# Cross attention: high and low parts of the turned probabilities taken 1024 wide from two bank pairs, scores in one bank pair, context and x transfers moved

## The chip, the cores and the metric

The kernel runs on one core of one Trainium2 chip. The metric is the device time of one execution in microseconds; the kernel before takes 2705.68 us in the median of 3 runs (2704.47 to 2709.49). A profile of one more execution is at hand. In its rows PE is TensorE's matmuls, PEld its weight loads, DVE is VectorE, ACT is ScalarE, POOL is GpSimd and SP is SyncE, the engine that issues most transfers; a q behind a name is the engine's queue.

## The reference, cut to what matters

The model has four residual steps on x, of shape (2, 512, 1024). The change lies in the third and at its two borders (the experts ahead of it, the fp8 MLP behind it).

```python
def xattn(q, k, v, mask):                       # q: layernorm(x); k and v: the context, (2, 1024, 256)
    xq = q.reshape(b, s, 8, 4, 32)              # 8 groups, 4 heads each: 32 heads of 32
    xk, xv = k.reshape(b, t, 8, 32), v.reshape(b, t, 8, 32)
    scores = einsum('bsgrd,btgd->bgrst', xq, xk) / sqrt(32) + mask
    probs = softmax(scores, axis=-1)
    return einsum('bgrst,btgd->bsgrd', probs, xv).reshape(b, s, 1024)

x = x + tanh(g_ffn[0]) * experts(layernorm(x))          # top 2 of 8 experts
x = x + tanh(g_xattn[1]) * xattn(layernorm(x), context, context, mask)
x = x + tanh(g_ffn[1]) * fp8_mlp(layernorm(x))
```

## The kernel before, in words

x lives in SBUF as eight tiles of 128 rows (four for each of the two batch elements). Products with full precision are made of float32r parts: a value is split into a high part (ScalarE's rounded copy) and a low part (VectorE's difference), and TensorE multiplies the parts.

Cross attention goes through 256 steps: tile n of 8, head h of 32, w = 32 n + h counted within a batch element. Every engine has its own program, written out by hand, which it goes through in order; semaphores alone couple them. The letters of the text stand for these pieces of one head:

- **S**, `scores` (L1250): two matmuls of 512 columns into a pair of PSUM banks, 0 and 1 or 2 and 3 in turn.
- **M**, `mask_max` (L1354), VectorE: mask and running minimum, from PSUM to SBUF, 1024 wide.
- **E**, `probs` (L1155), ScalarE: the exponential with its sum, SBUF to SBUF.
- **T**, `turn_probs` (L1262): eight 128 by 128 transposes of the probabilities, four into bank 4, four into bank 5.
- **H**, `high_probs` (L1165), ScalarE: the high part of the turned probabilities, 512 wide from each of banks 4 and 5.
- **L**, `low_probs` (L1363), VectorE: the low part, 512 wide from each bank. It frees the bank for the next T.
- **PV**, `pv` (L1279): the product with the values, for two heads at once, in two halves of eight matmuls, PV0 and PV1. PV0 waits for the L of both heads.
- **OB**, `turn_back` (L1289): the outputs of two heads turned back (ScalarE copies them out of and into PSUM at L1172 and L1184).

The loops run with a lag of three: in step w TensorE issues S(w), T(w-3) and one half of a PV, VectorE M(w) and L(w-3), ScalarE H(w-3) and E(w-1). PV0 of heads 2q and 2q+1 comes in step 2q+5, which is odd, with OB behind it; PV1 comes in step 2q+6. So TensorE's program for two steps is

```
odd step:  S  T  PV0  OB
even step: S  T  PV1
```

With heads 6, 13, 20 and 27 of a tile, while there is a next tile, TensorE also turns eight heads of the next tile's queries (`queries`, L1236), behind S and in the same bank pairs as the scores, and VectorE copies them out (L1343), between M and L.

Before the loop of each batch element comes `keys`: eight blocks of the context are copied and split by ScalarE (L1134, L1135) and VectorE (L1327, L1328), turned by TensorE (L1224) and copied out by both (L1143, L1337). The context blocks pass through two buffers. SyncE loads them (L1090), a block when the low part of the block two before it is done; the first one is loaded when all the experts' matmuls are done.

Between experts and attention VectorE does `keys`, then for each tile of x waits for the two results that GpSimd gathers from HBM (L1598), adds them (L1818) and takes the statistics (L1822), then copies the first queries. Behind the attention the whole of x is written to HBM (L1923), at the start of the MLP's stage, ahead of the MLP's first weights (L1929) on SyncE's queue; the MLP's first use of the weights is L2147. Between two stages all engines meet in a barrier.

Of the kernel before, what the change touches and what calls it, by code (L numbers as in the profile page):

```python
# [18 lines left out]
P = 128  # L19
B, S, D = 2, 512, 1024  # L20
TB = S // P
# [1011 lines left out]
def cross_attention(k):  # L1033
# [26 lines left out]
    k.tail_at = r.at  # L1060
    rk = k.Region(q_at)
    ks = [rk.take(f"a_ks{j}", [P, G1, 4, HD1], F32R) for j in range(2)]

    s_in = sem("a_mask_loaded")
    s_ctx = [sem(f"a_context_loaded{j}") for j in range(2)]
# [3 lines left out]
    s_S, s_m, s_p, s_t4, s_t5, s_h4, s_h5, s_c4, s_c5, s_pv, s_ot, s_ob, s_ri, s_on, s_add = [  # L1069
        sem(n) for n in ("a_scores a_masked a_probs a_bank4_written a_bank5_written a_bank4_hi a_bank5_hi a_bank4_copied "  # L1070
                         "a_bank5_copied a_pv a_outputs_copied a_outputs_turned a_sums_inverted a_outputs_normed "
                         "a_added").split()]
    s_nst = sem("a_next_stats")
# [5 lines left out]
    use_q = lambda n, g: n * (NH1 + QG) + (QH - 1) * (g + 1) + g + QG if n >= 0 else g  # L1079
    use_s = lambda n, h: n * (NH1 + QG) + h + (min(h // (QH - 1), QG) if n + 1 < NT else 0) + QG  # L1080
# [4 lines left out]

    def sync(sp):
        for n in range(B * KT1):
            if n >= 2:
                sp.wait_ge(s_kl, n - 1)
            sp.dma_start(ctx[n % 2][:], a["ctx"][n]).then_inc(s_ctx[n % 2], 16)  # L1090
            if n == KT1 - 1:
                sp.wait_ge(k.s_expert_added, 4)
                sp.dma_start(mask[:], a["mask"]).then_inc(s_in, 16)
# [30 lines left out]
    def scalar(act):  # L1124
        act.preload_act_table_set("exp_and_others")
        def keys(b):
            for t in range(KT1):
                n = b * KT1 + t
                act.wait_ge(s_ctx[t % 2], 16 * (n // 2 + 1))
# [4 lines left out]
                act.activation(V[:, t, :, 0, :], ctx[t % 2][:], ACT.Copy)  # L1134
                act.activation(ks[t % 2][:, :, 0:2, :], bc(ctx[t % 2][:], 2, 2), ACT.Copy).then_inc(s_kh, 1)  # L1135
                if t >= 1:
                    copy(b, t - 1)
# [8 lines left out]
        def queries(n):  # L1146
            act.wait_ge(s_qn, n + 1)
            if n >= 1:
                act.wait_ge(s_S, use_q(n - 2, QG - 1) + 1)
            act.activation(qs[:, :, 0:4:2, :], bc(qn[:], 2, 2), ACT.Copy).then_inc(s_qh, 1)  # L1150

        def probs(w):
            n, h = place(w)
            act.wait_ge(s_m, use_s(n, h) + 1)
# [3 lines left out]
        def high_probs(w):  # L1158
# [49 lines left out]
    def tensor(pe):  # L1208
        pe.wait_ge(k.s_expert_relu, NS)

        def keys(b):
            for t in range(KT1):
                n = b * KT1 + t
                pe.wait_ge(s_kl, n + 1)
                for half in range(2):
# [4 lines left out]
                    if t == 0 and half == 0 and b:  # L1220
                        pe.wait_ge(s_m, use_s(b * TB - 1, NH1 - 1) + 1)
# [6 lines left out]
        def queries(n, g):  # L1228

            u = use_q(n - 1, g)  # L1230
            if g == 0:
                pe.wait_ge(s_ql, n + 1)
            if u >= 2:
                pe.wait_ge(s_m, u - 1)
            for c in range(QH):
                ins = pe.transpose(bank[2 * (u % 2) + c // 4][:, c % 4 * P:c % 4 * P + P].bitcast(F32R),  # L1236
                                   qs[:, QH * g + c].rearrange("p t d -> p (t d)"), k.identr[:])
            ins.then_inc(s_S, 1)

        def scores(w):  # L1240
            n, h = place(w)
            u = use_s(n, h)
            if h == 0:
                pe.wait_ge(s_m, use_q(n - 1, QG - 1) + 1)
# [3 lines left out]
            pe.wait_ge(s_m, u - 1)  # L1248
            for half in range(2):
                ins = pe.matmul(bank[2 * (u % 2) + half], qT[n % 2][:, h, :], kT[:, h // REP, 512 * half:512 * half + 512],  # L1250
# [64 lines left out]
    def vector(dve):  # L1315
# [7 lines left out]
        def keys(b):  # L1323
            for t in range(KT1):
                n = b * KT1 + t
                dve.wait_ge(s_kh, n + 1)
                dve.tensor_tensor(V[:, t, :, 1, :], ctx[t % 2][:], V[:, t, :, 0, :].bitcast(F32), ALU.subtract)  # L1327
                dve.tensor_tensor(ks[t % 2][:, :, 2:4, :], bc(ctx[t % 2][:], 2, 2), ks[t % 2][:, :, 0:2, :].bitcast(F32),  # L1328
# [11 lines left out]
        def queries(n, g):  # L1340
            u = use_q(n - 1, g)
            dve.wait_ge(s_S, u + 1)
            dve.tensor_copy(qT[n % 2][:, QH * g:QH * g + QH, :],  # L1343
                            k.psum[:, 2 * (u % 2):2 * (u % 2) + 2, :].bitcast(F32R).rearrange("p b (h q) -> p (b h) q", q=P)
                            ).then_inc(s_m, 1)

        def mask_max(w):
            n, h = place(w)
            u = use_s(n, h)
            dve.wait_ge(s_S, u + 1)  # L1350
            if w >= NPB:
                dve.wait_ge(s_t5, w - NPB + 1)
            sc = k.psum[:, 2 * (u % 2):2 * (u % 2) + 2, :].rearrange("p b q -> p (b q)")
            dve.tensor_tensor_reduce(Pb[:, w % NPB, :], sc, mask[:, n % TB], -1.0, 3e38, ALU.add, ALU.min,  # L1354
                                     smin[:, n % 2, h:h + 1]).then_inc(s_m, 1)
# [954 lines left out]
```

## Time and profile before

| what | value |
|---|---|
| median of 3 runs | 2705.68 us |
| the profiled execution: its own time, and its span | 2710.15 us, 2708.4 us |
| busy share of the span: PE, PEld, DVE, ACT, POOL | 86%, 68%, 76%, 67%, 9% |
| busy in the stretch 1300 to 1400 us (attention): PE, PEld, DVE, ACT | 97.68, 84.77, 92.05, 89.15 us of 100 |
| TensorE's granted clock in that stretch | 1.00 |
| H, 512 wide (L1165), 512 of them | 277.4 us, 593 ns each |
| L, 512 wide (L1363), 512 of them | 328.6 us, 683 ns each |
| M, 1024 wide (L1354), 256 of them | 310.5 us, 1214 ns each |

The span is the time from the first to the last instruction on the core, and the execution's own time is 1.75 us more. A busy time counts an instruction from its start to its visible end; neighbours on one engine overlap by some tens of nanoseconds, so the distance from start to start is what an engine really spends. For TensorE the ends are modelled, and its busy share overstates how full it is.

### The profile page before, as it was taken

To read this page: it belongs to the slowest core of one execution; us is meant where nothing else is said; L and a number is where in the kernel's file an instruction comes from. 1 tells how busy PE (TensorE), PEld (TensorE's weight loads), DVE (VectorE), ACT (ScalarE), POOL (GpSimd) and SP (SyncE) were. 2 spreads that over 40 slices of the span, in tenths; PEclk is the share of its full clock that TensorE was granted. 3 is DMA by queue.
4 is the path that set the end of the run, shared out by engine and by line. 5 is a ranking of instruction groups with operands and counts; after the bars stand their busy time and mean duration, and the time that the engine had idled before them with its cause. 6 is when DMAs were issued, how large, how long until landed. Compare 5 with 4: busy or idle time off the path is not lost. (4 is left out here: it accounts for less than half of the span.)

```text
span 2708.4 us, 37723 instructions
## 1 busy us (share of the span) xinstructions
PE 2334.9 (86%) x12950; PEld 1849.1 (68%) x12950; DVE 2058.5 (76%) x3555; ACT 1825.7 (67%) x4187; POOL 238.5 (9%) x231
## 2 busy tenths in 40 slices
PE   6998889865399992899998999994289999999998
PEld 4665666632277772688887888883267778778777
DVE  4556666654488876899997999995987889888875
ACT  3566565642277762698887888895876767767754
POOL 1111111121200003010000101001300000000000
PEclk7689787767699995899998999997589999999999
DMA  8000000000665624000000000002000000000003
GB/s 314 1 1 1 1 1 1 1 0 2 250 224 181 216 100 182 1 1 1 1 1 13 1 1 1 1 2 78 8 24 20 20 20 24 20 20 24 20 8 125
DMA packets 33809, 129.67 MB, mean 48 GB/s; under 512 B 5354, under 2 KB 7427, under 8 KB 28948
## 3 DMA queue, kind: packets, MB, share of 16 engines
q1 hardware_dynamic: 29012, 110.48, 11.6%
q0 software_dynamic: 4608, 16.78, 1.6%
q8 instruction: 105, 1.72, 0.3%
q14 instruction: 84, 0.69, 0.1%
HBM read 161.33 MB, written 40.89 MB: 75 GB/s over the span
## 5 line engine op out<-in xcount | busy, mean ns | idle before, releaser
L1354 DVE CUSTOM_DVE_ANT_0 a_probs<-psum,mask 128x1024 f32<-128x1024 f32 x256 | 310.5, 1214 | 54.0 <-PE psum L1250 53.9
L1363 DVE TENSOR_TENSOR a_PT_lo<-psum,a_PT_hi 128x512 fp32r<-128x512 f32 x512 | 328.6, 683 | 14.4 <-ACT a_PT_hi L1165 14.3
L1165 ACT ACTIVATE a_PT_hi<-psum 128x512 fp32r<-128x512 f32 x512 | 277.4, 593 | 84.1 <-PE psum L1262 83.9
L1155 ACT ACTIVATE a_probs<-a_probs,a_smin 128x1024 f32<-128x1024 f32 x256 | 294.6, 1151 | 27.5 <-DVE a_smin L1354 27.5
L1262 PE MATMUL psum<-ident,a_probs 128*128 128x128 f32 x2048 | 277.8, 278 | 17.2 <-DVE a_PT_lo L1363 16.8
L1262 PEld LDWEIGHTS psum<-ident,a_probs 128*128 128x128 f32 x2048 | 234.0, 142 | 67.0 <-issue 34.9
L1279 PE MATMUL psum<-a_PT_hi,a_V 128*64 128x256 f32 x1024 | 278.3, 300 | 1.4 <-DVE a_PT_lo L1363 1.4
L1806 DVE TENSOR_TENSOR We_lo<-We_raw,We_hi 128x2048 fp32r<-128x2048 f32 x92 | 209.8, 2292 | 60.0 <-ACT We_hi L1640 59.9
L1279 PE MATMUL psum<-a_PT_lo,a_V 128*32 128x256 f32 x1024 | 236.3, 280 | 0.0
L1640 ACT ACTIVATE We_hi<-We_raw 128x2048 fp32r<-128x2048 f32 x92 | 176.1, 1918 | 78.1 <-PE psum L1709 54.8
L1963 ACT ACTIVATE f_v<-f_raw,f_inv 128x128 f32<-128x128 bf16 x512 | 156.1, 390 | 54.8 <-PE psum L2075 37.9
L1250 PE MATMUL psum<-a_kT,a_qT 128*128 128x512 f32 x512 | 178.5, 432 | 7.1 <-DVE a_qT L1343 5.0
L2123 PE MATMUL psum<-f_W1T_hi,f_DT_hi 128*128 128x512 f32 x448 | 180.5, 403 | 3.5 <-DVE f_DT_lo L2212 3.5
L2091 PE MATMUL psum<-f_W0T_hi,f_XT_hi 128*128 128x512 f32 x448 | 180.6, 403 | 0.0
L2123 PE MATMUL psum<-f_W1T_hi,f_DT_lo 128*128 128x512 f32 x448 | 175.1, 391 | 0.0
L2091 PE MATMUL psum<-f_W0T_lo,f_XT_hi 128*128 128x512 f32 x448 | 174.9, 390 | 0.0
L2091 PE MATMUL psum<-f_W0T_hi,f_XT_lo 128*128 128x512 f32 x448 | 174.8, 390 | 0.0
L2123 PE MATMUL psum<-f_W1T_lo,f_DT_hi 128*128 128x512 f32 x448 | 174.8, 390 | 0.0
L2075 PE MATMUL psum<-ident,f_v 128*128 128x128 f32 x512 | 79.9, 307 | 95.8 <-ACT f_v L1970 95.8
L1970 ACT ACTIVATE f_v<-f_v,f_scale 128x128 f32<-128x128 f32 x512 | 156.3, 392 | 0.0
L1707 PE MATMUL psum<-We_hi,e_HT_hi 128*128 128x512 f32 x368 | 149.0, 405 | 0.0
L1279 PEld LDWEIGHTS psum<-a_PT_hi,a_V 128*64 128x64 f32 x1024 | 138.7, 135 | 8.7 <-DVE a_PT_lo L1363 1.8
(296 smaller groups left out, 5268.8 us busy)
## 6 DMA issues: line engine op xcount, KB each, us to landing
We_raw<-in_we SPq DMA_DIRECT2D x92, 1024.0 KB
f_raw<-in_w SPq DMA_DIRECT2D x56, 256.0 KB, 2.6
e_hs<-e_slots SPq DMA_DIRECT2D x23, 512.0 KB, 3.4
e_results<-e_y SPq DMA_DIRECT2D x23, 512.0 KB, 2.6
X<-in_x SPq DMA_DIRECT2D x8, 512.0 KB, 8.3
out_x<-X SPq DMA_DIRECT2D x1, 4096.0 KB, 12.7
f_x<-out_x SPq DMA_DIRECT2D x8, 512.0 KB, 7.0
out_x<-f_x SPq DMA_DIRECT2D x8, 512.0 KB, 2.7
```

What stands on the lines that cost most here:

```text
L1155: act.activation(Pb[:, w % NPB, :], Pb[:, w % NPB, :], ACT.Exp, scale=-1.0, bias=smin[:, n % 2, h:h + 1], accum_out=rsum[:, n % 2, h:h + 1 ...
L1165: act.activation(PTh[j][:, 4 * half:4 * half + 4, h % 2, :], bank[4 + half].rearrange("p (c q) -> p c q", q=P), ACT.Copy).then_inc(done, 1)
L1250: ins = pe.matmul(bank[2 * (u % 2) + half], qT[n % 2][:, h, :], kT[:, h // REP, 512 * half:512 * half + 512], start=True, stop=True)
L1262: ins = pe.transpose(bank[4 + half][:, c * P:c * P + P], Pb[:, w % NPB, cols], k.ident[:])
L1279: ins = pe.matmul(dst, vals, pt[q % 2][:, c].rearrange("p e q -> p (e q)"), start=c == 0 and pt is PTh, stop=last and pt is PTh)
L1354: dve.tensor_tensor_reduce(Pb[:, w % NPB, :], sc, mask[:, n % TB], -1.0, 3e38, ALU.add, ALU.min, smin[:, n % 2, h:h + 1]).then_inc(s_m, 1)
L1363: dve.tensor_tensor(PTl[j][:, c, h % 2, :], bank[4 + half].rearrange("p (c q) -> p c q", q=P), PTh[j][:, c, h % 2, :].bitcast(F32), ALU.su ...
L1640: act.activation(Wh[(j * NU + u) % RING][:], raw[:, 2 * u:2 * u + 2, :], ACT.Copy).then_inc(s_whi, 1)
L1806: dve.tensor_tensor(Wl[g % RING][:], raw[:, 2 * u:2 * u + 2, :], Wh[g % RING][:].bitcast(F32), ALU.subtract).then_inc(s_wlo, 1)
L1970: ins = act.activation(v[i % 2][:, c, :], v[i % 2][:, c, :], ACT.Copy, scale=sc[:, i % 4, c:c + 1])
L2091: pe.matmul(bank[t % 4], x[:, t, kc, :], w[:, kc, :], start=i == 0, stop=False)
L2123: ins = pe.matmul(o, DT[t % 2][x][:, c, :], W1[w][:, c, cols], start=i == 0 and f > 0, stop=i == len(steps) - 1)
```

## The change

The turned probabilities get two pairs of banks, 2 and 3 or 4 and 5, which T and the turned queries use in turn (`turn_of` counts them, `pair` names the banks). T writes all eight transposes with no wait between the halves, and waits only for the pair's use before last. H and L become one instruction each, 1024 wide, over a pair. The scores keep a single pair, 0 and 1, so S(w) waits for M(w-1), where it waited for the use before last. PV0 waits for the L of both heads as before.

The first eight context blocks get buffers of their own (`a_first_ctx`, over the later place of one query buffer), and SyncE loads all of them in the last expert tile, when a quarter of its matmuls is done, ahead of the last three stores of expert results. The mask's load comes ahead of the second element's first context blocks. Each tile of x is written to HBM within the attention, as soon as its last half is added, and SyncE waits for all these writes at the attention's end; the MLP's stage begins with its weights.

```diff
     def sync(sp):
-        for n in range(B * KT1):
-            if n >= 2:
+        sp.wait_ge(k.s_expert_added, 4)
+        sp.dma_start(mask[:], a["mask"]).then_inc(s_in, 16)
+        for n in range(KT1, B * KT1):
+            if n >= KT1 + 2:
                 sp.wait_ge(s_kl, n - 1)
             sp.dma_start(ctx[n % 2][:], a["ctx"][n]).then_inc(s_ctx[n % 2], 16)
...
+        for n in range(NT):
+            sp.wait_ge(s_add, 2 * n + 2)
+            sp.dma_start(k.outv[:, n, :], X[:, n]).then_inc(s_spill, 16)
+        sp.wait_ge(s_spill, 16 * NT)
+
+    def first_context(sp):
+        for n in range(KT1):
+            sp.dma_start(ctx0[n][:], a["ctx"][n]).then_inc(s_ctx0, 16)
...
         def high_probs(w):
...
-            for half, turned, done in ((0, s_t4, s_h4), (1, s_t5, s_h5)):
-                act.wait_ge(turned, w + 1)
-                act.activation(PTh[j][:, 4 * half:4 * half + 4, h % 2, :], bank[4 + half].rearrange("p (c q) -> p c q", q=P),
-                               ACT.Copy).then_inc(done, 1)
+            u = turn_of["probs", w]
+            act.wait_ge(s_tt, u + 1)
+            act.activation(PTh[j][:, :, h % 2, :], pair(u).rearrange("p b (c q) -> p (b c) q", q=P), ACT.Copy).then_inc(s_th, 1)
...
         def scores(w):
...
-            pe.wait_ge(s_m, u - 1)
+            if w:
+                pe.wait_ge(s_m, w)
...
         def turn_probs(w):
-            n, h = place(w)
+            u = turn_of["probs", w]
             pe.wait_ge(s_p, w + 1)
-            for half in range(2):
-                if w >= 1:
-                    pe.wait_ge(s_c5 if half else s_c4, w)
-                for c in range(4):
-                    cols = slice((4 * half + c) * P, (4 * half + c + 1) * P)
-                    ins = pe.transpose(bank[4 + half][:, c * P:c * P + P], Pb[:, w % NPB, cols], k.ident[:])
-                ins.then_inc(s_t5 if half else s_t4, 1)
+            pe.wait_ge(s_tc, u - 1)
+            for c in range(KT1):
+                ins = pe.transpose(pair(u)[:, c // 4, c % 4 * P:c % 4 * P + P], Pb[:, w % NPB, c * P:c * P + P], k.ident[:])
+            ins.then_inc(s_tt, 1)
...
             if part == 0:
-                pe.wait_ge(s_c4, 2 * q + 2)
-                pe.wait_ge(s_c5, 2 * q + 2)
+                pe.wait_ge(s_tc, turn_of["probs", 2 * q + 1] + 1)
...
         def low_probs(w):
...
-            for half, high, done in ((0, s_h4, s_c4), (1, s_h5, s_c5)):
-                dve.wait_ge(high, w + 1)
-                c = slice(4 * half, 4 * half + 4)
-                dve.tensor_tensor(PTl[j][:, c, h % 2, :], bank[4 + half].rearrange("p (c q) -> p c q", q=P),
-                                  PTh[j][:, c, h % 2, :].bitcast(F32), ALU.subtract).then_inc(done, 1)
+            u = turn_of["probs", w]
+            dve.wait_ge(s_th, w + 1)
+            dve.tensor_tensor(PTl[j][:, :, h % 2, :], pair(u).rearrange("p b (c q) -> p (b c) q", q=P),
+                              PTh[j][:, :, h % 2, :].bitcast(F32), ALU.subtract).then_inc(s_tc, 1)
...
                 weights(j, e, sp.value_load(other_owner[0:1, j:j + 1], min_val=0, max_val=1) if j else None)
+            sp.wait_ge(s_ht, 2 * NS)
+            sp.wait_ge(s_used, NU * (NS - 1) + 1)
+            nxt.first_context(sp)
             for j in range(NS - 3, NS):
                 store(j)
-            sp.wait_ge(s_used, NS * NU)
             nxt.sync(sp)
...
         @block.sync
         def _(sp):
-            sp.dma_start(k.outv, X[:]).then_inc(s_spill, 16)
             sp.dma_start(b1[:], a["b1"]).then_inc(s_b, 16)
```

TensorE's instructions stand in the same order in both kernels; its waits alone differ. On ScalarE, in two steps in the middle of a tile (`a_probs` is E, `a_PT_hi` H, `a_OT` and `a_out` the outputs of two heads), before:

```order
L1155 ACTIVATE a_probs,a_rsum<-a_probs,a_smin 128x1024
L1184 ACTIVATE a_out<-psum,a_rinv 128x32 x2
L1165 ACTIVATE a_PT_hi_7268<-psum 128x4x128 x2
L1155 ACTIVATE a_probs,a_rsum<-a_probs,a_smin 128x1024
L1172 ACTIVATE a_OT_7279<-psum 64x256
L1165 ACTIVATE a_PT_hi_7267<-psum 128x4x128 x2
```

On ScalarE at the same place, now:

```order
L1179 ACTIVATE a_probs,a_rsum<-a_probs,a_smin 128x1024
L1207 ACTIVATE a_out<-psum,a_rinv 128x32 x2
L1189 ACTIVATE a_PT_hi_7268<-psum 128x8x128
L1179 ACTIVATE a_probs,a_rsum<-a_probs,a_smin 128x1024
L1195 ACTIVATE a_OT_7279<-psum 64x256
L1189 ACTIVATE a_PT_hi_7267<-psum 128x8x128
```

The place of H among the others is the same; its two instructions of four blocks have become one of eight, and VectorE's L changes in the same way.

On SyncE, from the last expert stores (`e_results`) to the attention's first loads, before:

```order
L1555 DMA e_results<-e_y_7240 128x1024
L1555 DMA e_results<-e_y_7238 128x1024
L1555 DMA e_results<-e_y_7239 128x1024
L1090 DMA a_ctx_7271<-in_ctx 128x256
L1090 DMA a_ctx_7272<-in_ctx 128x256
```

On SyncE at the same place, now (the last three of the eight new context loads stand first):

```order
L1114 DMA a_first_ctx_7292<-in_ctx 128x256
L1114 DMA a_first_ctx_7293<-in_ctx 128x256
L1114 DMA a_first_ctx_7294<-in_ctx 128x256
L1571 DMA e_results<-e_y_7240 128x1024
L1571 DMA e_results<-e_y_7238 128x1024
L1571 DMA e_results<-e_y_7239 128x1024
L1101 DMA mask<-in_mask 128x4096
```

The first eight context loads have moved ahead of the last three stores, and the mask ahead of the context of the second batch element.

On SyncE, from the second element's last context block to the MLP's first weights (`f_raw`; `f_bias` is a small bias), before:

```order
L1090 DMA a_ctx_7272<-in_ctx 128x256
L1529 UNCONDITIONAL_BRANCH
L1921 UNCONDITIONAL_BRANCH
L1923 DMA out_x<-X 128x8x1024
L1924 DMA f_bias_23554<-in_b 1x1024
L1929 DMA f_raw_23539<-in_w 128x1024
```

On SyncE at the same place, now:

```order
L1105 DMA a_ctx_7272<-in_ctx 128x256
L1109 DMA out_x<-X 128x1024 x8
L1545 UNCONDITIONAL_BRANCH
L1939 UNCONDITIONAL_BRANCH
L1941 DMA f_bias_22166<-in_b 1x1024
L1946 DMA f_raw_22151<-in_w 128x1024
```

The write of x has moved from behind the stage's border to ahead of it, in eight parts.

## Rows read from the trace of the kernel before

**Rows 1.** Timeline, all engines: start, length (us), engine, line, operation; idle in brackets.

```profile
1339.06 0.73 PE L1250 MATMUL psum<-a_kT,a_qT 128*128 128x512 f32 x2
...
1339.63 1.03 PE L1262 MATMUL psum<-ident,a_probs 128*128 128x128 f32 x8
1339.83 1.22 DVE L1354 CUSTOM_DVE_ANT_0 a_probs<-psum,mask 128x1024 f32<-128x1024 f32 x1 [0.51 <-PE psum L1250]
1340.27 1.09 ACT L1165 ACTIVATE a_PT_hi<-psum 128x512 fp32r<-128x512 f32 x2 [0.50 <-PE psum L1262]
...
1340.98 1.28 DVE L1363 TENSOR_TENSOR a_PT_lo<-psum,a_PT_hi 128x512 fp32r<-128x512 f32 x2
...
1341.43 0.63 PE L1250 MATMUL psum<-a_kT,a_qT 128*128 128x512 f32 x2
1341.78 0.95 PEld L1262 LDWEIGHTS psum<-ident,a_probs 128*128 128x128 f32 x8 [0.16 <-issue]
...
1342.73 0.36 PE L1279 MATMUL psum<-a_PT_hi,a_V 128*64 128x256 f32 x1
...
1343.84 0.63 PE L1289 MATMUL psum<-a_back,a_OT 64*128 64x32 f32 x4
...
1344.40 0.72 PE L1250 MATMUL psum<-a_kT,a_qT 128*128 128x512 f32 x2
```

**Rows 2.** Groups by line: busy us, mean ns, idle before; two 1024-wide copies from PSUM.

```profile
L1343 DVE CAST a_qT<-psum 128x1024 fp32r<-128x1024 f32 x32 | 38.8, 1215 | 3.0 <-PE psum L1236 3.0
...
L1627 ACT ACTIVATE e_y<-psum 128x1024 f32<-128x1024 f32 x23 | 23.2, 1007 | 11.5 <-PE psum L1709 11.5
```

**Rows 3.** Timeline of the attention's last steps: the last L, and the PV0 behind it.

```profile
1850.31 1.29 DVE L1363 TENSOR_TENSOR a_PT_lo<-psum,a_PT_hi 128x512 fp32r<-128x512 f32 x2 [1.11 <-ACT a_PT_hi L1165]
...
1851.70 0.30 PE L1279 MATMUL psum<-a_PT_hi,a_V 128*64 128x256 f32 x1 [0.69 <-DVE a_PT_lo L1363]
```

**Rows 4.** Timeline of VectorE: M at both ends of two steps with a query.

```profile
1330.45 1.20 DVE L1354 CUSTOM_DVE_ANT_0 a_probs<-psum,mask 128x1024 f32<-128x1024 f32 x1
...
1336.91 1.21 DVE L1354 CUSTOM_DVE_ANT_0 a_probs<-psum,mask 128x1024 f32<-128x1024 f32 x1
```

**Rows 5.** Timeline of TensorE in the first steps: S of heads 2 and 3, first T.

```profile
1094.68 2.37 PE L1250 MATMUL psum<-a_kT,a_qT 128*128 128x512 f32 x4 [0.58 <-DVE a_smin L1354]
1096.85 1.91 PE L1262 MATMUL psum<-ident,a_probs 128*128 128x128 f32 x8
```

**Rows 6.** Timeline of SyncE, ScalarE and VectorE between experts and attention.

```profile
1002.12 19.29 SPq L1555 DMA_DIRECT2D e_results<-e_y  x3
...
1024.38 0.42 ACT L1134 ACTIVATE a_V<-a_ctx 128x256 fp32r<-128x256 f32 x1 [2.01 <-DMA a_ctx<-in_ctx]
...
1051.46 2.60 DVE L1818 SCALAR_TENSOR_TENSOR X<-e_got,e_half,X 128x1024 f32<-128x1024 f32 x2
```

**Rows 7.** Waits between 1019 and 1110 us: total, times, longest.

```profile
ACT a_V L1134 <- DMA a_ctx<-in_ctx: 14.4, 6, 4.0
```

**Rows 8.** The tile of the gathered results: issues (ns, first and last start), landing.

```profile
L1598 POOL DMA_INDIRECT e_got<-e_results,e_sloti x16: 937/958/1564, 1024.8 to 1063.2; - x16
...
DMA to landing us min/median/max: 4.5/6.8/9.0
```

**Rows 9.** Timeline between attention and MLP.

```profile
1857.43 1.29 DVE L1370 BATCH_NORM_STATS2 stats<-X 128x6 f32<-128x512 f32 x2 [5.76 <-POOL X L1113]
...
1861.61 0.40 SPq L1923 DMA_DIRECT2D out_x<-X  x1
...
1862.59 1.81 SPq L1929 DMA_DIRECT2D f_raw<-in_w  x2
1874.99 1.22 DVE L2147 TENSOR_REDUCE f_amax<-f_raw 128x8 f32<-128x1024 bf16 x1 [16.03 <-DMA f_raw<-in_w]
```

**Rows 10.** Transfer issues of the whole run: queue, count, KB each, median us to landing.

```profile
f_raw<-in_w SPq DMA_DIRECT2D x56, 256.0 KB, 2.6
...
out_x<-f_x SPq DMA_DIRECT2D x8, 512.0 KB, 2.7
```

More of the change, by code:

```diff
@@ L1060, in cross_attention @@
     k.tail_at = r.at
+    rc = k.Region(q_at + NH1 * P * 4)
+    ctx0 = [rc.take(f"a_first_ctx{j}", [P, G1, HD1], F32) for j in range(KT1)]
+    ctx_of = lambda n: ctx0[n] if n < KT1 else ctx[n % 2]
     rk = k.Region(q_at)
@@ L1068, in cross_attention @@
                          "a_q_hi a_q_lo").split()]
[L1069 to L1073, printed above, removed]
+    s_S, s_m, s_p, s_tt, s_th, s_tc, s_pv, s_ot, s_ob, s_ri, s_on, s_add = [
+        sem(n) for n in ("a_scores a_masked a_probs a_turned a_turned_hi a_turned_copied a_pv a_outputs_copied "
+                         "a_outputs_turned a_sums_inverted a_outputs_normed a_added").split()]
+    s_nst, s_spill = sem("a_next_stats"), sem("x_spilled")
     s_mv, s_ve, s_rs = sem("a_meanvar"), sem("a_var_plus_eps"), sem("a_rstd")
@@ L1084, in cross_attention @@
     has_query = lambda n, h: h % (QH - 1) == QH - 2 and h // (QH - 1) < QG and n + 1 < NT
+    turn_of = {("queries", 0, g): g for g in range(QG)}
+    for b in range(B):
+        for step in range(W + LAG):
+            if step < W and has_query(*place(b * W + step)):
+                n, h = place(b * W + step)
+                turn_of["queries", n + 1, h // (QH - 1)] = len(turn_of)
+            if step >= LAG:
+                turn_of["probs", b * W + step - LAG] = len(turn_of)
+    pair = lambda u: k.psum[:, 2 + 2 * (u % 2):4 + 2 * (u % 2), :]
     def sync(sp):
-        for n in range(B * KT1):
-            if n >= 2:
+        sp.wait_ge(k.s_expert_added, 4)
+        sp.dma_start(mask[:], a["mask"]).then_inc(s_in, 16)
+        for n in range(KT1, B * KT1):
+            if n >= KT1 + 2:
                 sp.wait_ge(s_kl, n - 1)
             sp.dma_start(ctx[n % 2][:], a["ctx"][n]).then_inc(s_ctx[n % 2], 16)
-            if n == KT1 - 1:
-                sp.wait_ge(k.s_expert_added, 4)
-                sp.dma_start(mask[:], a["mask"]).then_inc(s_in, 16)
+        for n in range(NT):
[5 more added lines that the diff above has]
+            sp.dma_start(ctx0[n][:], a["ctx"][n]).then_inc(s_ctx0, 16)
     def rstd(pool, lo, hi, step):
@@ L1128, in keys @@
                 n = b * KT1 + t
-                act.wait_ge(s_ctx[t % 2], 16 * (n // 2 + 1))
+                if n < KT1:
+                    act.wait_ge(s_ctx0, 16 * KT1)
+                else:
+                    act.wait_ge(s_ctx[t % 2], 16 * (t // 2 + 1))
                 if t == 0 and b:
@@ L1220, in keys @@
                     if t == 0 and half == 0 and b:
-                        pe.wait_ge(s_m, use_s(b * TB - 1, NH1 - 1) + 1)
+                        pe.wait_ge(s_m, b * W)
+                        pe.wait_ge(s_tc, turn_of["probs", b * W - 1] + 1)
                     for c in range(4):
@@ L1233, in queries @@
             if u >= 2:
-                pe.wait_ge(s_m, u - 1)
+                pe.wait_ge(s_tc, u - 1)
             for c in range(QH):
-                ins = pe.transpose(bank[2 * (u % 2) + c // 4][:, c % 4 * P:c % 4 * P + P].bitcast(F32R),
+                ins = pe.transpose(pair(u)[:, c // 4, c % 4 * P:c % 4 * P + P].bitcast(F32R),
                                    qs[:, QH * g + c].rearrange("p t d -> p (t d)"), k.identr[:])
-            ins.then_inc(s_S, 1)
+            ins.then_inc(s_tt, 1)
         def scores(w):
             n, h = place(w)
-            u = use_s(n, h)
             if h == 0:
-                pe.wait_ge(s_m, use_q(n - 1, QG - 1) + 1)
+                pe.wait_ge(s_tc, turn_of["queries", n, QG - 1] + 1)
                 if n % TB == 0:
@@ L1247, in scores @@
                     pe.wait_ge(s_kcv, (n // TB + 1) * KT1)
-            pe.wait_ge(s_m, u - 1)
+            if w:
+                pe.wait_ge(s_m, w)
             for half in range(2):
-                ins = pe.matmul(bank[2 * (u % 2) + half], qT[n % 2][:, h, :], kT[:, h // REP, 512 * half:512 * half + 512],
+                ins = pe.matmul(bank[half], qT[n % 2][:, h, :], kT[:, h // REP, 512 * half:512 * half + 512],
                                 start=True, stop=True)
@@ L1340, in queries @@
         def queries(n, g):
-            u = use_q(n - 1, g)
-            dve.wait_ge(s_S, u + 1)
+            u = turn_of["queries", n, g]
+            dve.wait_ge(s_tt, u + 1)
             dve.tensor_copy(qT[n % 2][:, QH * g:QH * g + QH, :],
-                            k.psum[:, 2 * (u % 2):2 * (u % 2) + 2, :].bitcast(F32R).rearrange("p b (h q) -> p (b h) q", q=P)
-                            ).then_inc(s_m, 1)
+                            pair(u).bitcast(F32R).rearrange("p b (h q) -> p (b h) q", q=P)).then_inc(s_tc, 1)
         def mask_max(w):
             n, h = place(w)
-            u = use_s(n, h)
-            dve.wait_ge(s_S, u + 1)
+            dve.wait_ge(s_S, w + 1)
             if w >= NPB:
[L1352 to L1355, printed above, removed]
+                dve.wait_ge(s_tt, turn_of["probs", w - NPB] + 1)
+            dve.tensor_tensor_reduce(Pb[:, w % NPB, :], k.psum[:, 0:2, :].rearrange("p b q -> p (b q)"), mask[:, n % TB],
+                                     -1.0, 3e38, ALU.add, ALU.min, smin[:, n % 2, h:h + 1]).then_inc(s_m, 1)
         def low_probs(w):
```

26 lines of the change are left out of this document (12 added, 14 removed).

## The prediction, made before the changed kernel was run

> **What bounds the kernel now.** I read the page's busy shares first, then a stretch of the timeline, since the shares alone mislead: in the attention TensorE looks full, but so, nearly, do VectorE and ScalarE, and none of this says whom they wait for. The timeline does. In the middle of a tile the S of an even step starts at 1339.06 and that of the next even step at 1344.40 [rows 1], so a pair of steps takes 5.34 us. In it TensorE goes from piece to piece, and the only gap that matters is 0.16 us ahead of a T. VectorE waits 0.51 us for an S and ScalarE 0.50 us for a T. So TensorE's program sets the pace, by a small margin over something else: a chain through three engines that comes back to the same place in each pair. S of the even step, T behind it, H, L, then PV0 of the odd step (it needs both heads' L, and the second of these was made in the step just before), OB, and the next even S. Its times [rows 1]: T from 1339.63 to 1340.66, H from 1340.27 to 1341.36, L from 1340.98 to 1342.26, PV0 at 1342.73. From the end of an L to the matmul that waits for it pass 0.10 us (1851.60 to 1851.70 [rows 3]). So the chain is ready at 1342.36, and 0.37 us is all the cover it has. It is that short because H and L work by halves: H starts while T's second half runs, L while H's second half does.
>
> At the two borders transfers are in the way. ScalarE waits 14.4 us in all for context blocks [rows 7], and the MLP's first weights keep VectorE idle for 16.03 us [rows 9].
>
> **The change, part by part.** *H and L 1024 wide.* No row of before shows them, so they are priced by the nearest: a copy of 1024 from two banks takes ScalarE 1.007 us and VectorE 1.215 us [rows 2]. In the chain, H can now start only when all of T is done: 1340.66, and 0.04 for the hand-off (an S ends at 1339.79 and its M starts at 1339.83 [rows 1]), so 1340.70. H ends at 1341.71, L runs from 1341.75 to 1342.96 (M is over by 1341.05 and not in its way), and PV0 starts 0.10 later, at 1343.06: 0.33 us later than now. All that follows, 1.11 us to OB and 0.56 to the even S, is TensorE's own and stays. The pair goes from 5.34 to 5.67 us, since the next T hangs on that S. There are 128 pairs; 28 of them have a query (four in each tile but the last). A query in an odd step gives PV0 cover; one in an even step makes the chain and TensorE's program longer by the same, and now such a pair takes 6.46 us [rows 4], 1.12 more than others, more than the chain will add. I put these 28 at nothing, at most 0.1 us each. The other 100 give 100 x 0.33 = +33 us. With 0.05 us of doubt on H and on L the bounds are 0.23 and 0.43 a pair: +23 to +46 us with the query pairs. That ScalarE and VectorE spend less in all is worth nothing here, as both wait.
>
> The trace shows VectorE and ScalarE idle by half a microsecond in each pair [rows 1]. The Trainium skill (Perfetto Trace Analysis, Optimizing Scalar/DVE Operations) says to group operations into larger ones where the engine is saturated, and to break them up where it is not and makes other engines wait. By its first half one would count what a wide L saves against two narrow ones, 1.28 less 1.215 us in each of 256 steps, as a gain of 17 us, and come to 2673 us; by its second half the change goes the wrong way, which is what the chain above says.
>
> *T without waits inside.* The gap of 0.16 us goes, but the chain sets the pace then: worth nothing (what it is worth if the chain is not late is in the first rival).
>
> *Scores in one pair of banks.* S(w) now waits for M(w-1). In mid-tile, M of the even step ends at 1341.05 and TensorE reaches the odd S at 1341.43 [rows 1]: 0.38 us of cover, of which the hand-off takes some 0.1. M of the odd step comes behind L, from 1342.96 to 1344.2, and the next even S is due at 1344.73: 0.5 us of cover. So nothing there. At a batch's first steps there is no PV to cover it. S of heads 2 and 3 take 2.37 us together there [rows 5], so some 1.1 us each, and S and M in turn take 1.1 + 1.22 and two hand-offs, 2.4 us. S of head 1 would start at 1094.68, where that of head 2 stands now, that of head 3 4.8 us later, and the first T at 1100.6 and not at 1096.85: 3.7 us. A part of it comes back, as the next T no longer waits for an L. I take +3.5 for the first and +2.5 for the second element, and +0.5 for the later end of the last H and L of each: +7 us (4 to 9).
>
> *Context ahead of the attention.* SyncE loads eight blocks when a quarter of the last expert tile is done, so with three quarters of a tile's matmuls still ahead of the last store, which is out by 1021.4 (the last of three [rows 6]). Behind its new wait stand the last three stores; the first two become later, but only the gathers wait for them, and these wait for the third anyway. Then ScalarE's first copy no longer waits 2.01 us, nor the later ones, 14.4 us in all [rows 6, 7]. Behind these waits it would in places wait for TensorE's turned blocks, so I take 13.5 (12 to 14.4). Late next would be the gathered results, which VectorE needs at 1051.46 - 13.5 = 1038.0: the first gathers go out from 1024.8, some 1.3 us apart, and land in at most 9.0 us [rows 8], by 1036. Cover 2 us; later tiles need 4 us of VectorE and two gathers each. GpSimd's wait for the first tile's statistics moves with VectorE. So -13.5 us.
>
> *x written within the attention.* Seven of the eight writes lie beside matmuls, with the transfer engines idle. SyncE issues them behind the context loads and waits for the last, which goes out when the last sum is done, 1857.43, and takes 2.7 us [rows 9, 10]: 1860.1, 1.4 us later than VectorE's last statistics end now (1858.72). The border follows by up to 1.4 us, at some 1862.8. The first weights go out 0.5 us after it (now 0.98, with the write of x ahead) and land in 2.6 us [rows 10]: 1865.9, against 1874.99. That is -9 us (-10 to -7).
>
> **Sum.** +33 + 7 - 13.5 - 9 = +17.5 us. The profiled execution's 2710.15 us become 2727.7; it lies 4.5 us above the median of the runs, within their spread, and on the median the forecast is 2705.7 + 17.5 = 2723.2 us. With all bounds: 23 + 4 - 24.4 = +3 to 46 + 9 - 19 = +36 us, 2709 to 2742.
>
> **The rivals.** *1. The chain stays under cover, and the kernel gets faster.* It decides at H + L: if the two together take no more than 2.22 - 0.33 = 1.89 us, PV0 is not late, TensorE's program sets the pace without its gap, and a pair takes between 5.18 and 5.34, say 5.26. Then -0.08 x 128 = -10, + 7 - 22.5: -25 us, 2680. For it: two other lines gave the prices. Against it: both read PSUM at the same width. 0.12.
>
> *2. The chain costs half.* H and L come out between the two, 0.17 us a pair: +17 + 7 - 22.5 = +1, 2707 us. 0.10.
>
> *3. The border does not give its gain.* The gathered results are late, or the context lands late behind the expert stores; of 13.5 only the first 2 us come: +29, 2735. Against it: the landing times above. 0.07.
>
> *4. The one pair of score banks holds up TensorE.* If M comes 0.4 us later than worked out, the odd S waits some 0.2 us in each pair: +26 more, 2749. Against it is the cover of 0.38 and 0.5 us. 0.06. Matmul groups that take turns on different banks, so that one is emptied while the next is filled, are what the Trainium skill (Perfetto Trace Analysis, Optimizing Tensor Performance, Matmuls) asks for; by that rule this rival would be the likeliest, and by the rows its turns are covered.
>
> **How the numbers follow.** The forecast has 0.65, with its own range 2709 to 2742. What a measurement can tell from no change is 0.2%, 5.4 us. Faster by more: rival 1 and a little of rival 2, 0.14. Within it: most of rival 2 and the low end of the forecast, 0.10. Slower: the rest, 0.76. The range that should hold 8 in 10 is 2704 to 2740: it leaves out rivals 1 and 4 and the forecast's far end.
>
> **What would show it.** In the profile after: H near 1.0 us and L near 1.2 us; even S to even S 5.67 us in mid-tile, with PV0 waiting for L and a gap of about 0.3 us on TensorE ahead of it; VectorE waiting for H in each step; TensorE's first S waiting for M; ScalarE's copies of the context without waits for transfers, and the first add of gathered results some 13 us sooner; the MLP's first maximum about 3 us after the weights' issue, not 12. The prediction is wrong if PV0 does not wait, if H and L differ much from 1.0 and 1.2 us, or if VectorE waits for gathers.

## The result, and the profile after

The changed kernel takes 2726.15 us in the median of 4 runs (2722.62 to 2728.28), the kernel before, run beside it, 2705.93 us (2704.47 to 2709.49). The ratio is 1.0087, with a 95% interval of 1.0069 to 1.0105: slower by 20.2 us between the medians (the interval stands for 19 to 28), where 17.5 were forecast. The profiled execution takes 2728.28 us (span 2726.6), 18.1 us more than that of before.

The loop lost more than the borders gained. In the groups of the page by line (busy us, mean ns, idle of the engine ahead of them), the rows that answer to [rows 2] are these:

```profile
L1379 DVE TENSOR_TENSOR a_PT_lo<-psum,a_PT_hi 128x1024 fp32r<-128x1024 f32 x256 | 312.9, 1222 | 92.5 <-ACT a_PT_hi L1189 92.1
L1189 ACT ACTIVATE a_PT_hi<-psum 128x1024 fp32r<-128x1024 f32 x256 | 262.8, 1026 | 132.4 <-PE psum L1283 132.4
...
L1299 PEld LDWEIGHTS psum<-a_PT_hi,a_V 128*64 128x64 f32 x1024 | 138.2, 135 | 50.1 <-DVE a_PT_lo L1379 43.1
```

H takes 1026 ns and L 1222 ns. The last columns are the chain, read backwards: TensorE's PV idles for L, VectorE's L for H, ScalarE's H for T. How the wait comes about is seen in the timeline of one pair, which answers to [rows 1]:

```profile
1398.23 0.73 PE L1274 MATMUL psum<-a_kT,a_qT 128*128 128x512 f32 x2
...
1398.80 1.03 PE L1283 MATMUL psum<-ident,a_probs 128*128 128x128 f32 x8
...
1399.87 1.03 ACT L1189 ACTIVATE a_PT_hi<-psum 128x1024 fp32r<-128x1024 f32 x1 [0.78 <-PE psum L1283]
...
1400.93 1.22 DVE L1379 TENSOR_TENSOR a_PT_lo<-psum,a_PT_hi 128x1024 fp32r<-128x1024 f32 x1 [0.70 <-ACT a_PT_hi L1189]
1401.08 1.03 PE L1283 MATMUL psum<-ident,a_probs 128*128 128x128 f32 x8
...
1402.21 0.13 PEld L1299 LDWEIGHTS psum<-a_PT_hi,a_V 128*64 128x64 f32 x1 [0.34 <-DVE a_PT_lo L1379]
...
1403.85 0.73 PE L1274 MATMUL psum<-a_kT,a_qT 128*128 128x512 f32 x2
```

T of the even step ends at 1399.83, H starts 0.04 us later, L follows H, and PV0 starts 0.06 us after L's end, at 1402.21, after 0.34 us of idle. From T's end to PV0 pass 2.38 us, where it was 2.07 [rows 1]. The next even S is at 1403.85, so the pair takes 5.62 us against 5.34.

At the start border, the timeline of SyncE, ScalarE and VectorE (for [rows 6]) shows the context in place and the first gathered result added at 1039.62, not at 1051.46:

```profile
1013.35 4.52 SPq L1114 DMA_DIRECT2D a_first_ctx<-in_ctx  x8
1017.91 4.92 SPq L1571 DMA_DIRECT2D e_results<-e_y  x3
...
1023.80 0.42 ACT L1158 ACTIVATE a_V<-a_first_ctx 128x256 fp32r<-128x256 f32 x1
...
1039.62 2.60 DVE L1836 SCALAR_TENSOR_TENSOR X<-e_got,e_half,X 128x1024 f32<-128x1024 f32 x2
```

All that lies ahead of the change is later in this execution: the last of the experts' matmuls stands at 1021.04, before at 1019.62. In the timeline of TensorE, before and after:

```profile
1019.62 0.39 PE L1709 MATMUL psum<-We_hi,e_HT_lo 128*128 128x512 f32 x1
```

```profile
1021.04 0.39 PE L1727 MATMUL psum<-We_hi,e_HT_lo 128*128 128x512 f32 x1
```

From it to the first add pass 18.58 us instead of 31.84, so the gain is 13.26 us.

At the end border (for [rows 9]) the last write of x goes out with the last statistics, and the weights behind the barrier no longer stand behind a write:

```profile
1884.96 0.33 SPq L1109 DMA_DIRECT2D out_x<-X  x1
1884.96 1.29 DVE L1386 BATCH_NORM_STATS2 stats<-X 128x6 f32<-128x512 f32 x2 [5.76 <-POOL X L1134]
...
1889.29 0.31 SPq L1941 DMA_DIRECT2D f_bias<-in_b  x1
1889.65 13.41 SPq L1946 DMA_DIRECT2D f_raw<-in_w  x4
1893.06 1.22 DVE L2163 TENSOR_REDUCE f_amax<-f_raw 128x8 f32<-128x1024 bf16 x1 [6.57 <-DMA f_raw<-in_w]
```

From the start of the last statistics to the first maximum of the weights pass 8.10 us instead of 17.56 [rows 9]: 9.46 us gained.

### The profile page after: what moved, and what is told of

Read it like the earlier page. It is cut to its first block and busy times, and to the rows that moved or that the text cites. A ratio compares the mean times of both kernels' runs of the same rounds, so it can differ in the third digit from the quotient of the medians.

```text
span 2726.6 us, 37218 instructions
## 1 busy us (share of the span) xinstructions
PE 2356.7 (86%) x12950; PEld 1857.7 (68%) x12950; DVE 2053.4 (75%) x3299; ACT 1812.4 (66%) x3931; POOL 238.4 (9%) x231
## 5 line engine op out<-in xcount | busy, mean ns | idle before, releaser
L1379 DVE TENSOR_TENSOR a_PT_lo<-psum,a_PT_hi 128x1024 fp32r<-128x1024 f32 x256 | 312.9, 1222 | 92.5 <-ACT a_PT_hi L1189 92.1
L1189 ACT ACTIVATE a_PT_hi<-psum 128x1024 fp32r<-128x1024 f32 x256 | 262.8, 1026 | 132.4 <-PE psum L1283 132.4
L1283 PE MATMUL psum<-ident,a_probs 128*128 128x128 f32 x2048 | 269.9, 275 | 9.4 <-DVE a_PT_lo L1379 6.4
L1283 PEld LDWEIGHTS psum<-ident,a_probs 128*128 128x128 f32 x2048 | 239.4, 142 | 43.6 <-ACT a_probs L1179 13.5
L1299 PEld LDWEIGHTS psum<-a_PT_hi,a_V 128*64 128x64 f32 x1024 | 138.2, 135 | 50.1 <-DVE a_PT_lo L1379 43.1
```

The source lines that it names most:

```text
L1189: act.activation(PTh[j][:, :, h % 2, :], pair(u).rearrange("p b (c q) -> p (b c) q", q=P), ACT.Copy).then_inc(s_th, 1)
L1283: ins = pe.transpose(pair(u)[:, c // 4, c % 4 * P:c % 4 * P + P], Pb[:, w % NPB, c * P:c * P + P], k.ident[:])
L1299: ins = pe.matmul(dst, vals, pt[q % 2][:, c].rearrange("p e q -> p (e q)"), start=c == 0 and pt is PTh, stop=last and pt is PTh)
L1379: dve.tensor_tensor(PTl[j][:, :, h % 2, :], pair(u).rearrange("p b (c q) -> p (b c) q", q=P), PTh[j][:, :, h % 2, :].bitcast(F32), ALU.sub ...
```

## The experiments

My theory: the loop is slower because the wide H and L lengthen the chain T, H, L, PV0 past the work that TensorE has beside it. The rivals: the one pair of score banks does it (S waits for M); each wide instruction costs its share by itself; the moved transfers disturb the loop. Each result below is the difference from the kernel before, run beside it on the same chip, with its 95% interval. The table at the end has the distances read from VectorE's timeline: the pair, the time from the M of step 8 to that of step 127 (both elements added), and that from step 0 to step 8.

**e1: H and L by halves again.** Banks and transfers stay as changed.

```diff
-            act.wait_ge(s_tt, u + 1)
-            act.activation(PTh[j][:, :, h % 2, :], pair(u).rearrange("p b (c q) -> p (b c) q", q=P), ACT.Copy).then_inc(s_th, 1)
+            for half, turned, count, done in ((0, s_t1, w + 1, s_h1), (1, s_tt, u + 1, s_th)):
+                act.wait_ge(turned, count)
+                act.activation(PTh[j][:, 4 * half:4 * half + 4, h % 2, :],
+                               pair(u)[:, half].rearrange("p (c q) -> p c q", q=P), ACT.Copy).then_inc(done, 1)
...
             for c in range(KT1):
...
+                if c == 3:
+                    ins.then_inc(s_t1, 1)
```

(The second part is in `turn_probs`. L likewise, in two halves that wait for s_h1 and s_th.)

> The changed kernel with H and L cut in two again, each half 512 wide and H's first half waiting for the first four transposes of T only; one pair of score banks and two pairs of turned banks stay. Chain theory (the loop is slower because the wide H and L make PV0 late): in the changed kernel's pair, T of the odd step at 1401.08 and a distance of 0.79 from T to the PV behind it (1398.80 to 1399.59) would let PV0 go at 1401.87; it goes at 1402.21. With halves L is done 1.70 us after the even T's end as before, so by 1401.53, and PV0 is not late: the pair falls by 0.34 to 5.28 us, 100 pairs give -34, and the kernel takes some 2692 us (2685 to 2700). Score-bank theory (S waiting for M is what slows the loop): pair stays at 5.6 us and the time at 2726 or a little above.

Measured: 2674.17 us against 2701.51, -27.3 us (-32 to -25), where the 2692 expected stand for -14 on 2705.9. The score banks are as changed, and the loss is gone: that rival falls. In the view of waits between 1100 and 1800 us (total us, times, longest), TensorE's loads for PV waited for L 90 times in the changed kernel and wait 7 times here; first the changed kernel, then this one:

```profile
PEld psum L1299 <- DVE a_PT_lo L1379: 35.5, 90, 1.7
```

```profile
PEld psum L1304 <- DVE a_PT_lo L1386: 5.3, 7, 0.9
```

The gain on the changed kernel is larger than expected: from M 8 to M 127 it is 40.8 us and not 34, and 3.5 us more come back between M 0 and M 8. Of the loop's part, the 26 pairs with a query give 12.6 us, where nothing was expected of them. In the changed kernel's timeline, an odd step with a query looks so:

```profile
1351.54 1.23 DVE L1371 CUSTOM_DVE_ANT_0 a_probs<-psum,mask 128x1024 f32<-128x1024 f32 x1
...
1353.14 0.63 PE L1274 MATMUL psum<-a_kT,a_qT 128*128 128x512 f32 x2
...
1353.47 1.22 DVE L1379 TENSOR_TENSOR a_PT_lo<-psum,a_PT_hi 128x1024 fp32r<-128x1024 f32 x1 [0.70 <-ACT a_PT_hi L1189]
1353.61 0.79 PE L1260 MATMUL psum<-identr,a_qs 128*128 128x128 f32 x8
...
1354.84 1.06 PE L1283 MATMUL psum<-ident,a_probs 128*128 128x128 f32 x8 [0.44 <-DVE a_PT_lo L1379]
...
1358.20 1.22 DVE L1371 CUSTOM_DVE_ANT_0 a_probs<-psum,mask 128x1024 f32<-128x1024 f32 x1
```

The query takes one of the two pairs of turned banks, so the T behind it needs the pair that the T of the step before still holds, and waits for that one's L: the same L for which PV0 would wait, but now T stands behind it too, and T's 0.8 us no longer covers anything. From M to M such a pair takes 6.66 us (1351.54 to 1358.20), against 5.95 in the timeline of the kernel before:

```profile
1350.49 1.23 DVE L1354 CUSTOM_DVE_ANT_0 a_probs<-psum,mask 128x1024 f32<-128x1024 f32 x1 [0.50 <-PE psum L1250]
...
1352.56 0.80 PE L1236 MATMUL psum<-identr,a_qs 128*128 128x128 f32 x8
...
1356.44 1.22 DVE L1354 CUSTOM_DVE_ANT_0 a_probs<-psum,mask 128x1024 f32<-128x1024 f32 x1
```

With halves (e1) the T of such a step does not wait:

```profile
1337.79 0.80 PE L1263 MATMUL psum<-identr,a_qs 128*128 128x128 f32 x8
...
1338.42 1.06 PE L1286 MATMUL psum<-ident,a_probs 128*128 128x128 f32 x8
```

**e2: the changed loop alone**, with the context loads and the write of x as before (their lines put back).

> The changed attention alone: context loads and the write of x as before. Chain theory: +30 us for the pairs and +9.5 for fills and tails, nothing from the borders: 2705.9 + 39.5 = 2745 us (2741 to 2750). If a part of the loss belongs to the moved transfers (context loads or x writes that share something with the loop), less: 2735 or lower.

Measured: 2744.57 us, +43.1 us (39 to 47), where +39.5 was expected. **e3: the moved transfers alone**, on the loop of before.

> The moved transfers alone, on the loop of before: -13.3 us at the start and -9.5 at the end, 2705.9 - 22.8 = 2683 us (2680 to 2687), with the pair at 5.34 us. If the gains are bound up with the new loop (the late end of the old one swallows a part of them), 2690 or above.

Measured: 2678.59 us, -22.9 us (-27 to -17), with the pair at 5.34. The two parts add up: 43.1 - 22.9 = 20.2 us, what the whole change costs (the intervals are 8 and 10 us wide, so the exact agreement is chance). The loop itself takes 700.4 us in e2 and 671.2 in e3, against 701.0 in the changed kernel and 671.0 in that of before. So the transfers do not disturb the loop, nor does the loop swallow their gain.

**e4: S waits for the M of the step before**, in the kernel before.

```diff
-            pe.wait_ge(s_m, u - 1)
+            if w:
+                pe.wait_ge(s_m, use_s(*place(w - 1)) + 1)
```

> The kernel before, with one edit: S waits for the M of the step before, as if there were one pair of score banks; H and L by halves, transfers as before. Chain theory: S and M in turn only where no PV covers M, at each element's first steps, so +7 (3 to 9): 2713 us, and the pair stays at 5.34. Score-bank theory: S is late by 0.2 us or more in each pair, +26 and more: 2735 us.

Measured: 2711.08 us, +9.6 us (5 to 12), with the pair at 5.34. So the one pair of banks costs nothing inside the loop of before. Its price is at the first steps, M 0 to M 8: 49.6 us for both elements, against 44.4 in the profile of before and 42.7 to 42.8 in e3, e8 and e11, whose loops are that of before.

**e5: H alone by halves; e6: L alone by halves.** The edits are the two halves of e1's; in e6 both halves of L wait for the end of the wide H.

> The changed kernel with H alone cut in two (its first half waits for the first four transposes); L stays 1024 wide and waits for both. Chain theory: in the run with both halved H is done 0.70 us after the even T's end; a wide L of 1.22 and the hand-offs make that 2.0, and TensorE comes to PV0 2.2 after that end, so PV0 is still not late: the pair near 5.31 us and the time near that of both halved, 27 us below the kernel before (20 to 29), 2679 us on a chip where that takes 2706. Width theory (each wide instruction costs its share by itself, whatever it is beside): half of the 47 us between the changed kernel and the one with both halved, so about 4 us below the kernel before.

> The changed kernel with L alone cut in two, both halves behind the end of a wide H. Chain theory: the halves can't start sooner, and take 1.28 against 1.22 us, so the pair gets longer by 0.06, to 5.68 us: 27 us above the kernel before (23 to 30). Width theory: half of the loss comes back, about 4 us below the kernel before.

Measured: e5 2684.95 us against 2705.83, -20.9 us (-25 to -18); e6 2725.83 us, +20.0 us (17 to 24). Nearly all is in H. Cutting L alone brings nothing, since its first half still has to wait for the whole of H; the width theory wanted some -4 in both. In e6's waits PV's loads stand behind L as often as in the changed kernel:

```profile
PEld psum L1299 <- DVE a_PT_lo L1381: 40.6, 90, 1.7
```

Two sizes were off. In e5 plain pairs are as short as in e1 (5.31), but pairs with a query in the odd step take 6.18 us against 5.96, so the cut of L is worth something there. In e6 the profile shows the loop 7.7 us longer than the changed kernel's, with a pair of 5.68, as expected, while the times show no difference between the two kernels (+20.0 and +20.2); with intervals of 3 to 5 us a part of 7 may hide in them, and this was not followed further.

**e7: more cover, H and L still wide.** OB goes ahead of PV0, and ScalarE copies its input ahead of E.

```diff
-                q = step - LAG - 2
+                q = step - LAG - 4
+                if 0 <= q < W and q % 2 == 0:
+                    turn_back((b * W + q) // 2)
+                q += 2
                 if 0 <= q < W:
                     pv((b * W + q) // 2, q % 2)
-                q -= 2
-                if 0 <= q < W and q % 2 == 0:
-                    turn_back((b * W + q) // 2)
```

(On ScalarE, `outputs` moves from the start of the odd step to between H and E of the even one.)

> The changed kernel with H and L wide, but with more work of TensorE ahead of PV0: OB goes ahead of PV0 in the odd step (and ScalarE copies the outputs for it ahead of E, not behind). Chain theory: OB's 0.56 us cover PV0's wait of 0.34, so the pair falls from 5.62 to 5.3 us with nothing done to H and L: 20 to 28 us below the kernel before. If the wide H and L slow the loop in another way than through PV0's wait (VectorE or ScalarE at their bound, PSUM ports), the pair stays above 5.5 us: 10 to 20 us above the kernel before.

Measured: 2681.72 us, -24.1 us (-29 to -22). Not one instruction is narrower, and the loss is gone. The timeline of the odd step:

```profile
1394.80 1.23 DVE L1379 TENSOR_TENSOR a_PT_lo<-psum,a_PT_hi 128x1024 fp32r<-128x1024 f32 x1
...
1395.39 1.04 PE L1283 MATMUL psum<-ident,a_probs 128*128 128x128 f32 x8
...
1396.35 0.63 PE L1309 MATMUL psum<-a_back,a_OT 64*128 64x32 f32 x4
...
1396.91 0.33 PE L1299 MATMUL psum<-a_PT_hi,a_V 128*64 128x256 f32 x1
```

L ends at 1396.03 (its start and its length added), and PV0 comes to its turn at 1396.91, behind OB. The view of waits, 1100 to 1800 us, has 6 waits of PV's loads for L left, out of 90:

```profile
PEld psum L1299 <- DVE a_PT_lo L1379: 1.9, 6, 0.5
```

This is the sharpest of the runs: it leaves the suspected instructions as they are and covers the waiting behind them. It is not quite pure. The new order by itself is worth 2.3 us on the loop of before (e10 against e3 in the table), and the T behind a query still waits for L: pairs with a query in the odd step take 6.50 us, against 5.95 before.

**e8 and e11: one border each**, on the loop of before.

> Only the context loads moved, on the loop of before. By the two profiles -13.3 us: 2705.9 becomes 2692.6 (2690 to 2696), ratio 0.995. If the gain at the start is taken back later (expert stores or gathers late), less than 8 us.

> Only the write of x moved into the attention, on the loop of before. By the two profiles -9.5 us (7 to 11), ratio 0.9965. If the end's gain needs the moved context loads as well (both queue on SyncE), less than 5 us.

Measured: 2690.00 us against 2705.83, -15.8 us (-19 to -12), and 2690.39 against 2701.26, -10.9 us (-15 to -7). Together -26.7, against -22.9 for both at once in e3, which the intervals allow. In the profiles the borders agree closely: from the last expert matmul to the first add pass 18.58 us in e8 and 18.57 in e3, and the border of e11, in the timeline of VectorE and SyncE, is that of the changed kernel (7.93 us from the statistics to the maximum):

```profile
1842.99 0.33 SPq L1096 DMA_DIRECT2D out_x<-X  x1
1843.00 1.29 DVE L1374 BATCH_NORM_STATS2 stats<-X 128x6 f32<-128x512 f32 x2 [5.77 <-POOL X L1117]
...
1850.93 1.22 DVE L2149 TENSOR_REDUCE f_amax<-f_raw 128x8 f32<-128x1024 bf16 x1 [6.40 <-DMA f_raw<-in_w]
```

**e9 and e10: the way to a faster kernel.** e9 is e1 with OB first as in e7; e10 is e3 with OB first.

> The changed kernel with both H and L cut in two and OB ahead of PV0. Chain theory: with halves PV0 is no longer late, so the cover that OB adds is worth nothing against the chain; what is left is the order alone, which made the pair 5.25 with wide H and L against 5.31 with halves: 0.06 x 119 = 7 us more than halving alone, 34 us below the kernel before (28 to 38). If the wait for PV0 had still been there with halves, another 10 us or more; if halving and reordering both only remove the same wait and nothing else, 27 us below, as for halving alone.

> The kernel before with the transfers moved and OB ahead of PV0; two pairs of score banks and one of turned banks as before. Chain theory: its chain was under cover by 0.37 us, so more cover brings nothing; its gap of 0.16 us ahead of T (T waits for L in the one pair of turned banks) stays: the pair stays at 5.3 us, and the time 23 to 27 us below the kernel before, some 8 us above the run with halves and OB first. If PV0's wait was a hidden bound before the change too, 34 us below the kernel before.

Measured: e9 2670.25 us against 2701.26, -31.0 us (-41 to -26; ratio 0.9876, 0.9850 to 0.9902); e10 2675.13 us, -26.1 us (-34 to -18; ratio 0.9905, 0.9875 to 0.9935). Both beat the kernel before and the changed one. By their intervals e1, e9 and e10 can't be put in order; by the loop's length, 653 us against 660 and 669, e9 is ahead. Its loop is 6.9 us shorter than that of e1, where 7 were expected of the order alone. In e10 the pair falls only from 5.34 to 5.28 us, so PV0's wait was no hidden bound of the kernel before; the time alone (-34 to -18) would not exclude it.

| kernel | pair, us | M 8 to M 127, both | M 0 to M 8, both | against before, us |
|---|---|---|---|---|
| before | 5.34 | 671.0 | 44.4 | |
| changed | 5.62 | 701.0 | 52.4 | +20.2 |
| e2 loop alone | 5.62 | 700.4 | 52.3 | +43.1 |
| e3 transfers alone | 5.34 | 671.2 | 42.8 | -22.9 |
| e4 S waits for M | 5.34 | 671.1 | 49.6 | +9.6 |
| e1 H, L halves | 5.31 | 660.1 | 48.9 | -27.3 |
| e5 H halves | 5.31 | 665.9 | 49.6 | -20.9 |
| e6 L halves | 5.68 | 708.7 | 52.4 | +20.0 |
| e7 OB first | 5.25 | 665.3 | 50.9 | -24.1 |
| e9 halves, OB first | 5.25 | 653.2 | 49.2 | -31.0 |
| e10 transfers, OB first | 5.28 | 668.9 | 42.6 | -26.1 |

## Why the prediction was right or wrong

The sign and the cause were right. The size came near, 17.5 us against 20.2, but partly by luck: one step of the sum failed, and errors cancelled in the loop and at the end border. Counted in the profiles, from the last of the experts' matmuls to the end of the span, the changed kernel takes 16.8 us longer (1705.6 against 1688.8); the rest of the 20.2 belongs to no term of the sum.

*What bounds the kernel.* Right. The chain stood 0.37 us behind TensorE's program, and a longer H and L brought it to the front: e1 shortens the chain, e7 lengthens its cover, and either removes the loss. The places named for it are those in the profile: PV0 waits for L, L for H.

*H and L wide.* The prices held: 1.026 and 1.222 us, estimated at 1.007 and 1.215. The plain pair grew by 0.28 us, where 0.33 was worked out: T's end to PV0 grew by 0.31, as the hand-off from L to PV0 took 0.06 us and not 0.10, and 0.03 came back between PV0 and the next S. One sign named for it was missed: VectorE does not wait for H in each step, but in one step of a pair (115 waits between 1100 and 1800 us, 77.7 us in all).

*The 28 pairs with a query at nothing.* This step failed. "A query in an odd step gives PV0 cover" left out that queries now take their turn in the pairs of turned banks. The T behind such a query waits for the L ahead of PV0, so the cover is gone, and the pair grows by 0.71 us (5.95 to 6.66). With the query in the even step the pair fell from 6.46 to 6.27 us, which is beyond the 0.1 that I allowed, the other way. In the first element, from M 8 to M 126, 15 such pairs went from 97.0 to 101.2 us, and 44 others from 238.1 to 247.7, 0.22 each: 0.17 for the 15 that stand behind a query, 0.24 for the rest. So the +33 for 100 plain pairs was too much, by some 11, and the nothing for the others too little, by some 8; the loop's +29.9 (M 8 to M 127, both elements) came near the forecast because two errors stood against each other. In the expectation for e1 the same step told at once: 34 us were expected of the loop, and 40.8 came back.

*T without waits inside.* As forecast the wait went and brought nothing: in the view of waits, 1100 to 1800 us, T's loads waited 32.6 us in all with no other engine named, and 0.6 in the changed kernel. New waits came in its place: T's loads for E (13.5 us) and T for L (6.4 us). With the chain out of the way e1's loop is 10.9 us shorter than that of before: 0.03 us in each plain pair and 0.44 in each pair with a query in the even step (6.46 to 6.02). Whether T's missing wait gives this, or the queries' move to other banks, was not tested.

*Scores in one pair of banks.* Right in the loop (e4: the pair stays). At the start the first S wait for M, 2.55 us from M to M (2.4 forecast):

```profile
1084.10 1.23 DVE L1371 CUSTOM_DVE_ANT_0 a_probs<-psum,mask 128x1024 f32<-128x1024 f32 x1 [1.31 <-PE psum L1274]
...
1085.39 1.22 PE L1274 MATMUL psum<-a_kT,a_qT 128*128 128x512 f32 x2 [1.33 <-DVE a_smin L1371]
...
1086.65 1.22 DVE L1371 CUSTOM_DVE_ANT_0 a_probs<-psum,mask 128x1024 f32<-128x1024 f32 x1 [1.31 <-PE psum L1274]
```

From M 0 to M 8 the elements lost 3.5 and 4.5 us, and the ends 0.8 and 0.7: +9.5 where +7 was forecast, just past the bound of 9. Against the starts of e3 (23.7 and 19.1 us) both would be a little more. The excess is not the score banks': e4, which changes their wait alone, loses 5.2 us from M 0 to M 8 against the profile of before (6.9 against e3), where 6 was the forecast, and in e1, with the same single pair but narrow H and L, 3.5 us of the changed kernel's 8.0 are gone. So what was left out is that the wide H and L cost at the first steps too, 0.8 us in the first element and 2.7 in the second.

*Context ahead of the attention.* Right: 13.26 us in the profile, 13.5 forecast; gathers and stores stayed under cover.

*x written within the attention.* The total is right, 9.46 against 9, but its two parts are not. The last write was to hold the border up by up to 1.4 us; it holds it up by 0.15 (4.33 us from the last statistics to the first issue behind the border, before 4.18 [rows 9]). And VectorE's first maximum, which waits for the first weights, came 3.41 us after their issue, not 2.6.

*The rivals.* None came. The rule of the Trainium skill (Perfetto Trace Analysis, Optimizing Scalar/DVE Operations), to break operations up where the engine isn't saturated and others wait for it, is borne out by e1 and e5: in e5 the cut of H alone is worth 41 us against the changed kernel, where ScalarE stands idle for 132.4 us ahead of H. e6 sets its limit: L cut alone, behind a wide H, brings nothing. What the Trainium skill (Perfetto Trace Analysis, Optimizing Tensor Performance, Matmuls) asks for, groups of matmuls that take turns on different banks, was worth something at the elements' first steps only (e4).

## What to carry to other kernels

Before joining two instructions into one, ask who waits for the first half: here the wide instructions saved ScalarE and VectorE busy time (H 277.4 to 262.8 us, L 328.6 to 312.9), but the next engine could start only at the end of the whole, and each plain pair grew by 0.28 us. Measure the slack of the chain that comes back to the same engine, here 0.37 us in 5.34, and count every step's kind apart, above all those in which another user takes a turn in the same buffers. If the chain is too long, moving independent work of the waiting engine ahead of the wait can do nearly as much as shortening it: here 24.1 us below the kernel before (e7) against 27.3 (e1).

## What the runs showed that was not expected

The stretch ahead of the attention, in which no edit changes an instruction, differs between profiled executions by up to 13 us. The timeline of TensorE has the same group of matmuls at 612.54 us in the changed kernel and at 599.86 in e2:

```profile
612.54 9.64 PE L716 MATMUL psum<-ctxT,inT 128*128 128x512 f32 x16 [1.60 <-ACT inT L428]
```

```profile
599.86 8.92 PE L716 MATMUL psum<-ctxT,inT 128*128 128x512 f32 x16 [1.60 <-ACT inT L428]
```

The busy times of the first 600 us (PE, PEld, DVE, ACT, POOL, with instruction counts, then granted clock, transfer share and GB/s) show a granted TensorE clock of 0.76 in the first and 0.78 in the second, both means over stretches at its lower level (1.2 GHz) and at its upper one (2.4 GHz):

```profile
0.00:600.00 600.00, 505.76 (x2433) 358.42 (x2433) 347.15 (x933) 338.56 (x806) 92.62 (x140) 0.76 0.10 36
```

```profile
0.00:600.00 600.00, 494.46 (x2454) 350.27 (x2454) 355.36 (x947) 343.52 (x815) 99.02 (x146) 0.78 0.10 36
```

Why it was granted more in one than in the other was not tested. It means that two single profiles of this kernel can't be compared by their spans to better than that; in the stretch of the attention where it was read (1300 to 1400 us) the granted clock is 1.00, the upper level, and the distances from M 8 to M 127 in loops of the same make repeat to 0.6 us (671.0 to 671.2, and 701.0 and 700.4 in the table). Those from M 0 to M 8 repeat less well (44.4 and 42.7 for the loop of before). From these distances the terms of the loop above were taken.
